# Values in overlapping strips, and constants and first position rows loaded a stage earlier, in a two-layer attention kernel

## The edit

Values are stored four times over, as one strip of 22 columns for each of the four patch columns, so that the 14x22 keys of a patch lie behind each other in DRAM. A step stores 8 pieces (4 strips, for even and for odd image rows) in place of one. A unit's values come in two loads, of 2x112 and 84 keys, and the cuts of the keys are 112, 112 and 84. Identity and mask of the window stage are loaded near the end of the first stage; the third group of keys is issued after the copy of the identity, and the queries of the next two groups wait for the first. The flash stage's first position queries (`qv`, `qh`) and 3584 of 4096 columns of its first position rows (`p`) are loaded during the tables stage.

```diff
@@ qkv_phase
-                sp.dma_start(rows(v_out, t * TOK), v_o[:, par].rearrange("p k h a d -> p k (h a d)")
-                             ).then_inc(stored[par], 16)
+                for i in range(across):
+                    left = min(max(i * WIN_X - 3, 0), cols - KEY_X)
+                    strip = v_strips[i, ds(t * WIN_Y, WIN_Y)].rearrange("(k f) c w -> f c k w", f=fold)
+                    for f in range(fold):
+                        sp.dma_start(strip[f], v_o[f * cols + left:f * cols + left + KEY_X, par].rearrange(
+                            "p k h a d -> p k (h a d)")).then_inc(stored[par], 16)
...
             load(steps - 1, 1)
+            consts.load(sp)
             for t in range(steps - 4, steps):
                 store(t, t % 2)
@@ WindowConstants (new)
+        self.mask = m.sb("mask", [P, 9, KEY_Y * KEY_X], F16)
+        self.ident = m.sb("id", [P, P])
+        self.loaded = m.sem("loaded")
+        ctx.callback(m.clear_semaphores)
+    def load(self, sp):
+        sp.dma_start(self.ident[:], self.identity).then_inc(self.loaded, 16)
+        sp.dma_start(self.mask[:], self.masks).then_inc(self.loaded, 16)
@@ window_phase
-    CUTS = ((0, 5), (5, 10), (10, 14))
+    WIDE = 112
+    CUTS = ((0, WIDE), (WIDE, 2 * WIDE), (2 * WIDE, NK))
...
-                for c, (r0, r1) in enumerate(CUTS):
-                    row = b * rows_ * cols + (top_of(y) + r0) * cols + left_of(x)
-                    sp.dma_start(v_sb[0:(r1 - r0) * KEY_X, u % VB, c], patch(v, row, (r1 - r0, KEY_X))
-                                 ).then_inc(v_in[u % VB], 16)
-
-            sp.dma_start(ident[:], identity).then_inc(const_in, 16)
+                top = b * rows_ + top_of(y)
+                keys = v_strips[x, top:top + KEY_Y].rearrange("r c w -> (r c) w")
+                sp.dma_start(v_sb[0:WIDE, u % VB, 0:2], keys[0:2 * WIDE].rearrange("(c p) w -> p c w", p=WIDE)
+                             ).then_inc(v_in[u % VB], 16)
+                sp.dma_start(v_sb[0:NK - 2 * WIDE, u % VB, 2], keys[2 * WIDE:NK]).then_inc(v_in[u % VB], 16)
+
             load_queries(sp, 0)
-            sp.dma_start(mask_sb[:], masks).then_inc(const_in, 16)
...
-            for g in range(3):
-                load_keys(act, g)
-            act.wait_ge(const_in, 32)
+            load_keys(act, 0)
+            load_keys(act, 1)
+            act.wait_ge(consts.loaded, 32)
             nc.scalar.activation(id_big[:], ident[:], ACT.Copy, scale=MASK_SCALE).then_inc(mask_made, 1)
+            load_keys(act, 2)
...
+            pool.wait_ge(q_first, 64)
             for g in range(1, QB):
                 load_queries(pool, g)
@@ FirstHead (new)
+        self.done = seq - TOK
+        self.qv = m.sb("qv", [P, 2, seq + 2], F16)
+        self.qh = m.sb("qh", [P, 2, seq + 2], F16)
+        self.p = m.sb("p", [P, 2, 2, seq + 2], F16)
+    def load_biased(self, sp, q_stored, q_tab):
+        for stored in q_stored:
+            sp.wait_ge(stored, 16 * (self.seq // TOK // 2))
+        for a in range(2):
+            sp.dma_start(self.qv[(1 - a) * HD:(2 - a) * HD, 0, 0:self.seq], q_tab[0, 4 + 2 * a, 0:HD, :]
+                         ).then_inc(self.q_in, 16)
+    def load_shared(self, sp, q_stored, q_tab):
+        for half, kind in ((0, 1), (1, 0)):
+            sp.dma_start(self.qh[half * HD:(half + 1) * HD, 0, 0:self.seq], q_tab[0, 4 * kind, 0:HD, :]
+                         ).then_inc(self.q_in, 16)
+    def load_places(self, sp, p_stored, p_tab):
+        for stored in p_stored:
+            sp.wait_ge(stored, 16 * (self.done // TOK))
+        for part in range(2):
+            for a in range(2):
+                sp.dma_start(self.p[a * HD:(a + 1) * HD, 0, part, 2:2 + self.done], p_tab[part, 0, 0:HD, 0:self.done]
+                             ).then_inc(self.p_in, 16)
@@ tables_phase
                 store(t)
+                if t == per_b + 1:
+                    ahead.load_biased(sp, q_stored, q_tab)
+                if t == per_b + 3:
+                    ahead.load_shared(sp, q_stored, q_tab)
+                if t == steps - 2:
+                    ahead.load_places(sp, p_stored, p_tab)
@@ flash_phase
-            for i in range(15):
+            for part in range(2):
+                for a in range(2):
+                    sp.dma_start(p_sb[a * HD:(a + 1) * HD, 0, part, 2 + ahead.done:2 + seq],
+                                 p_tab[part, 0, 0:HD, ahead.done:seq]).then_inc(p_in[0], 16)
+            for i in range(8, 15):
                 load_piece(0, i)
```

More of the change, by code:

```diff
@@ L128, in in_pairs, with qkv_phase @@
     step(steps - 1, steps // 2 - 1, 1, 1)
-def qkv_phase(nc, n_tok, seq, x, norm_w, w_qkv, rope, identity, qk_t, v_out):
+def qkv_phase(nc, n_tok, seq, cols, x, norm_w, w_qkv, rope, identity, qk_t, v_strips, consts):
     steps = n_tok // TOK
@@ L139, in qkv_phase @@
     ROW_UP = Q_SCALE
+    fold = P // cols
+    N_STORE = 16 * (2 + across * fold)
     assert Q_SCALE == V_SCALE
@@ L197, in _ @@
             for s in stored:
-                sp.sem_inc(s, 48)
+                sp.sem_inc(s, N_STORE)
             def load(t, par):
@@ L232, in _ @@
             for s in stored:
-                sp.wait_ge(s, 48 * (steps // 2 + 1))
+                sp.wait_ge(s, N_STORE * (steps // 2 + 1))
         @block.scalar
@@ L257, in step @@
                 act.wait_ge(qk_made, made(t))
-                act.wait_ge(stored[par], 48 * (i + 1))
+                act.wait_ge(stored[par], N_STORE * (i + 1))
                 for c in range(2):
@@ L388, with __init__, window_phase @@
 MASK_SCALE = 32768.0
-def window_phase(nc, batches, rows_, cols, qk_t, v, masks, identity, ctx_out):
+class WindowConstants:
+    def __init__(self, nc, ctx, masks, identity):
+        m = Mem(nc, ctx, "wc")
+        self.masks, self.identity = masks, identity
+        self.mask = m.sb("mask", [P, 9, KEY_Y * KEY_X], F16)
[5 more added lines that the diff above has]
+        sp.dma_start(self.mask[:], self.masks).then_inc(self.loaded, 16)
+def window_phase(nc, batches, rows_, cols, qk_t, v_strips, consts, ctx_out):
     bands, across = rows_ // WIN_Y, cols // WIN_X
@@ L424, in window_phase @@
         m = Mem(nc, ctx, "win")
-        mask_sb = m.sb("mask", [P, 9, NK], F16)
-        ident = m.sb("id", [P, P])
+        mask_sb, ident = consts.mask, consts.ident
         id_big = m.sb("id_big", [P, P], F16)
@@ L443, in window_phase @@
         o_ps = m.psum("o_ps", [P, 2, NH, 2, HD])
-        const_in, mask_made, t_cleared = m.sem("const_in"), m.sem("mask_made"), m.sem("t_cleared")
+        mask_made, t_cleared = m.sem("mask_made"), m.sem("t_cleared")
         q_in = [m.sem(f"q_in{p}") for p in range(QB)]
@@ L523, in turn @@
                         pe.wait_ge(pt_lo, 2 * (n - 1) + a + 1)
-                    for c, (r0, r1) in enumerate(CUTS):
-                        tr = nc.tensor.transpose(t_ps[0:(r1 - r0) * KEY_X, a, c * P:(c + 1) * P],
-                                                 p_sb[:, n % 2, a, r0 * KEY_X:r1 * KEY_X], ident[:])
+                    for c, (k0, k1) in enumerate(CUTS):
+                        tr = nc.tensor.transpose(t_ps[0:k1 - k0, a, c * P:(c + 1) * P], p_sb[:, n % 2, a, k0:k1], ident[:])
                     tr.then_inc(turned, 1)
@@ L531, in weigh @@
                 if n % 2 == 0:
-                    pe.wait_ge(v_in[u % VB], 48 * (u // VB + 1))
+                    pe.wait_ge(v_in[u % VB], 32 * (u // VB + 1))
                     if u >= 2:
@@ L538, in weigh @@
                     for x, width in ((0, 2 * HD), (1, HD)):
-                        for c, (r0, r1) in enumerate(CUTS):
-                            w = (r1 - r0) * KEY_X
+                        for c, (k0, k1) in enumerate(CUTS):
+                            w = k1 - k0
                             mm = nc.tensor.matmul(o_ps[:, u % 2, h].rearrange("p a d -> p (a d)")[:, 0:width],
@@ L546, in weigh @@
                 mm.then_inc(weighed, 1)
-            pe.wait_ge(const_in, 32)
+            pe.wait_ge(consts.loaded, 32)
             pe.wait_ge(mask_made, 1)
@@ L572, in low_part @@
                     dve.wait_ge(pt_hi, 2 * n + a + 1)
-                    nc.vector.tensor_tensor(pt[0:5 * KEY_X, n % 2, 1, a], t_ps[0:5 * KEY_X, a, 0:3 * P],
-                                            pt[0:5 * KEY_X, n % 2, 0, a], ALU.subtract).then_inc(pt_lo, 1)
+                    nc.vector.tensor_tensor(pt[0:WIDE, n % 2, 1, a], t_ps[0:WIDE, a, 0:3 * P],
+                                            pt[0:WIDE, n % 2, 0, a], ALU.subtract).then_inc(pt_lo, 1)
             def finish(u):
@@ L612, in high_part @@
                     act.wait_ge(turned, 2 * n + a + 1)
-                    nc.scalar.activation(pt[0:5 * KEY_X, n % 2, 0, a], t_ps[0:5 * KEY_X, a, 0:3 * P], ACT.Copy
+                    nc.scalar.activation(pt[0:WIDE, n % 2, 0, a], t_ps[0:WIDE, a, 0:3 * P], ACT.Copy
                                          ).then_inc(pt_hi, 1)
-            for g in range(3):
-                load_keys(act, g)
```

(48 more changed lines are left out.)

## The program it belongs to

```python
h = rope2d(rmsnorm(x, norm1_w))
qkv = h @ w_qkv                                  # split into q, k, v, heads of 64
kn, vn = gather(k), gather(v)                    # 7x7 neighbours of every token
logits = einsum('bxynd,bxynkd->bxynk', q, kn) / sqrt(64)
x = x + einsum('bxynk,bxynkd->bxynd', softmax(logits), vn) @ w_proj + b_proj
x = x + geglu(rmsnorm(x, norm2_w), ...)
t = layernorm(x as 4096 tokens)
q, k, v = t @ Wq + bq, t @ Wk + bk, t @ Wv + bv
p = positional_encoding @ Wpos
score = (einsum(q + u_bias, k) + rel_shift(einsum(q + v_bias, p))) / sqrt(256)
t = x + softmax(score) @ v @ Wout + bout
t = t + ffn(layernorm(t))                        # routed half of the tokens
```

## Where the time went without the edit

| what | us |
|---|---|
| median of 3 executions | 4961.74 (4957.35 to 4965.37) |
| profiled execution, its own time | 4956.73 |
| its span in the trace | 4954.9 |
| first stage (q, k, v) | 0 to about 226 |
| window stage | 226.7 to about 590 |
| tables stage, end | about 1081 |
| flash stage, first matmul | 1104.2 |

### Profiler output for the unedited kernel

The page is one execution under the profiler, slowest core; times in us unless marked ns, Lnnn a source line. Parts: engine busy times, 40 slices in busy tenths (PEclk is TensorE's granted clock), DMA queues, the critical chain, the costliest instruction groups (busy, mean ns, idle before and its releaser), DMA issues. The chain is left out here.

```text
span 4954.9 us, 111111 instructions
## 1 busy us (share of the span) xinstructions
PE 4606.1 (93%) x42376; PEld 3096.4 (62%) x42376; DVE 3868.0 (78%) x7469; ACT 3968.8 (80%) x5063; POOL 661.8 (13%) x740
## 2 busy tenths in 40 slices
PE   7788798769999999999999999999999999978996
PEld 4466566435666666666666666666666666656674
DVE  7588754856888888888888888888888888866676
ACT  3376544648999999999999999999999999964542
POOL 4245432530000000000000000000000000002110
PEclk9899899888999999999999999999999999999998
DMA  5666432779999999999999999999999999961112
GB/s 190 192 161 153 134 98 81 253 224 338 352 362 348 353 357 351 342 355 362 348 349 366 344 349 349 354 357 347 362 339 353 358 343 340 338 225 43 42 34 68
DMA packets 515737, 1364.34 MB, mean 275 GB/s; under 512 B 51840, under 2 KB 232960, under 8 KB 510144
## 3 DMA queue, kind: packets, MB, share of 16 engines
q1 hardware_dynamic: 488448, 1316.98, 75.5%
q0 software_dynamic: 18112, 32.56, 2.6%
q10 hardware_dynamic: 8704, 8.39, 0.8%
HBM read 707.53 MB, written 650.18 MB: 274 GB/s over the span
## 5 line engine op out<-in xcount | busy, mean ns | idle before, releaser
L2174 DVE TENSOR_TENSOR f_lo<-f_t_ps,f_hi 128x512 f16<-128x512 f32 x2048 | 1319.0, 686 | 362.9 <-ACT f_hi L2218 309.7
L2224 ACT ACTIVATE f_s<-f_s,f_neg_max 128x1024 f32<-128x1024 f32 x1024 | 1171.7, 1144 | 4.9 <-DVE f_neg_max L2167 4.9
L2212 ACT ACTIVATE f_g<-f_g_ps 128x1024 f32<-128x1024 f32 x1024 | 1050.1, 1025 | 101.3 <-PE f_g_ps L2071 61.2
L2116 PE MATMUL f_t_ps<-f_id,f_s 128*128 128x128 f32 x8192 | 1122.5, 280 | 9.4 <-DVE f_lo L2174 9.4
L2116 PEld LDWEIGHTS f_t_ps<-f_id,f_s 128*128 128x128 f32 x8192 | 874.7, 141 | 376.8 <-issue 296.7
L2218 ACT ACTIVATE f_hi<-f_t_ps 128x1024 f16<-128x1024 f32 x1024 | 1050.1, 1026 | 13.2 <-PE f_t_ps L2116 12.4
L2160 DVE CUSTOM_DVE_ANT_0 f_s<-f_s_ps,f_s,f_run_max 128x1024 f32<-128x1024 f32 x768 | 979.4, 1275 | 33.6 <-issue 21.2
L2064 PE MATMUL f_g_ps<-f_p,f_qv 128*128 128x512 f16 (+1 forms) x2240 | 617.6, 364 | 39.0 <-DMA f_qh<-q_tab 31.4
L2128 PE MATMUL f_o_ps<-f_v,f_hi 128*128 128x129 f16 x8192 | 650.8, 221 | 0.4 <-ACT f_hi L2218 0.4
L2098 PE MATMUL f_s_ps<-f_k,f_qc 128*128 128x512 f16 x2048 | 611.5, 380 | 28.0 <-DVE f_run_max L2160 26.9
L2128 PEld LDWEIGHTS f_o_ps<-f_v,f_hi 128*128 128x128 f16 x8192 | 563.4, 98 | 12.1 <-ACT f_hi L2218 0.5
(11 more groups left out here) (230 smaller groups left out, 5840.8 us busy)
## 6 DMA issues: line engine op xcount, KB each, us to landing
f_s<-g_tab SPq DMA_DIRECT2D x1024, 512.0 KB, 5.9
g_tab<-f_g SPq DMA_DIRECT2D x768, 512.0 KB, 4.7
g_tab<-f_g SPq DMA_DIRECT2D x256, 576.0 KB, 4.5
qk_t<-qkv_qk_o SPq DMA_DIRECT2D x32, 512.0 KB, 4.3
q_tab<-tab_qo SPq DMA_DIRECT2D x16, 1024.0 KB, 4.9
win_q<-qk_t POOLq DMA_DIRECT2D x60, 256.0 KB, 8.9
win_v<-v_rows SPq DMA_DIRECT2D x128, 110.0 KB
v_tab<-tab_vo SPq DMA_DIRECT2D x16, 516.0 KB, 3.6
```

Of the source, the lines that this page charges most:

```text
L2116: tr = nc.tensor.transpose(t_ps[:, k, :], s_sb[:, n % RING, k * P:(k + 1) * P], id_sb[:])
L2174: nc.vector.tensor_tensor(lo_sb[:, n % 2, ks], t_ps[:, ks], hi_sb[:, n % 2, ks], ALU.subtract).then_inc(lo_half, 1)
L2212: nc.scalar.activation(g_sb[:, c * CH:(c + 1) * CH], g_ps[:], ACT.Copy).then_inc(g_copied, 1)
L2224: nc.scalar.activation(s_sb[:, n % RING], s_sb[:, n % RING], ACT.Exp, bias=neg_max[:, t % 2:t % 2 + 1], scale=sc).then_inc(exped, 1)
```

## A guess before measuring

The three places changed were taken as bound by loads, not arithmetic. Terms -12 + 4 - 15 - 15 + 2 = -36 us against 4962 gave 4926 us, range 4906 to 4948.

## Timing with the edit

Faster: a run takes 0.86% less time than it did.

The changed kernel takes 4914.05 us (median of 6 executions, 4906.29 to 4924.07) against 4955.6 us for the kernel before (6 executions, 4948.87 to 4965.37): ratio 0.9914, 95% interval 0.9903 to 0.9925, 41.5 us less. The forecast was 4926 us, 4906 to 4948. Two executions at a much lower granted clock, 6345.31 us at 0.682 in the run with three loads of 110, 110 and 88 keys and 11054.96 us at 0.413 in the run with the values as rows again, are left out of ratios and medians, and the trace of the first is read for counts alone.

A forecast was written before the change was run, and what follows sets the result against it.

The forecast's parts named there:

- some 2 MB to wait for at the opening of the window stage: Window stage start: only first queries and two key groups awaited, landing 13 to 14 us after opening; 12 us less.
- the last value store, in eight pieces: End of the stage before the window stage: eight pieces instead of one hold back the last stores by about 4 us.
- 15 of the 24 us of waits for values: Inside the window stage: the same bytes in two loads a patch over 112 partitions save 15 us of TensorE's waits.
- begin its products 7 us after its first load: Attention (flash) stage start: four short loads remain, put at 7 us where 22.2 us passed before; 15 us less.
- 2 us for two more barriers: Two more sets of semaphores with their barriers: 2 us added.
- The slower way: First stage: strip stores at 1.64 us each exceed SyncE's idle time, 61 us more, about 4987 us; chance of slower 0.08.

## Afterwards

### Why the prediction was right on the whole, and where its terms missed

The main cause of the 41.5 us is that the value loads of the window stage became quick. With the values stored and loaded as rows again, and all else as in the changed kernel, it took 4944.2 us, 30 us more than the 4914.05. A patch's values used to be loaded as 5, 5 and 4 rows of 22 keys. Such a load took 987 ns to issue in the median, SyncE could not keep ahead, and TensorE waited 24.2 us for values. Now one load brings 2x112 keys, with an outermost count of 112 on both sides, and one brings 84; they issue in 313 and 486 ns, TensorE no longer waits for values, and the window stage takes 307.3 us from first score to last weighing where it took 334.2.

The outermost count is the number of items in the first dimension of a transfer's description, on its side in DRAM and on its side in SBUF; the old loads had 5 or 4 in DRAM and 110 or 88 in SBUF. The loads were slow because such a pair of counts has only a small common divisor. The number of loads and the run in DRAM are not the reason. With the same run loaded in three pieces of 115, 125 and 68 keys the kernel took 4958.0 us, as long as before; in three pieces of 110, 110 and 88 it took 4921.2; in three of 103, 103 and 102 it took 5375.5 (one execution), with a wait at each of the 64 patches. The Trainium skill's page "DMA: Bandwidth & Descriptors", in "Why a DMA increments its semaphore by 16 and not by 1", says that a transfer uses the largest number of engines, up to 16, that divides the outermost counts of both sides. That gives 5, 5 and 4 engines before; 16 and 14 after; 5, 5, 4 and 11, 11, 11 and 1, 1, 6 in the three runs. The measured times fall in that order, and the traces agree: beside the 308 packets of 1024 bytes of a patch SyncE's queue has 14.0 packets of 4 bytes before and 30.1 after, 14.0, 33.1 and 8.0 in the three runs, which are those sums (14, 30, 14, 33, 8).

The traces do not name the engine of a packet. An estimate from their packet times: before, the value rows fill 21.3% of the time of 16 engines, 3.4 engines' worth. On five engines that is 0.68 of each, and the other queues add 0.42 on the mean over all 16. Those five would be full (the sum is 1.1) while the mean of all reads 0.63 in this stretch. That the same five are meant each time is not shown.

Point by point:

- The forecast had some 2 MB to wait for at the opening of the window stage, 13 to 14 us, 12 us less. From the opening to the first score it was 13.2 us, 12.6 us less. But this is not a gain of its own, as the sum took it: with the values back as rows and the early constants kept, the first score started 12.5 us earlier and the stage ended 2.3 us earlier, and the waits for values rose from 24.2 to 35.6 us.
- The forecast had the last value store, in eight pieces, hold back the end of the first stage by 4 us. This is the step that failed. From the last store's issue to the next stage it was 2.7 us more (9.27 for 6.54), near what was forecast; but the stage had already lost 9.3 us by then. Together it is 12.0 us. The eight stores take 3.2 to 4.0 us of issue and stand ahead of the loads of a later step in SyncE's program, and ScalarE waits 22.5 us for the rope load where it waited 7.2. Issued ahead of the stores, the same loads are in time: waits of 7.4 us, the last stores 10.4 us earlier, 4908.4 us in all (ratio 0.9893, interval 0.9873 to 0.9912, which overlaps that of the changed kernel). The forecast had compared the added issue time with SyncE's idle time, 7.7 us a step, and priced nothing beyond the last step; room in the sum does not help a load that is issued behind the stores.
- The forecast let 15 of the 24 us of waits for values go away. All of them did, and the stage became 2.7 us shorter beyond that, 26.9 us in all. TensorE's granted clock went from 0.92 to 1.00 in the stretch from 410 to 500 us; that the 2.7 us come from it is likely and not shown. The forecast took the number of loads and the issue time as the price and had no reason for the slow issue.
- The forecast had the flash stage begin its products 7 us after its first load, 15 us less. It was 4.9 us after its opening, 17.6 us less (22.6 before; the forecast had counted 22.2 from the load behind the first). With these loads put back into the flash stage the kernel took 4930.1 us, ratio 0.9954.
- The forecast took 2 us for two more barriers. The barriers show nothing of the kind: from the last weighing of the window stage to the first load of the MLP it takes 11.6 us, 11.2 before. In their place the tables stage's last stores queue behind the early load of position rows: they take 0.7 to 2.8 us each to issue where 0.4 us is usual, and it is 10.5 us from the last store to the flash stage's opening, 4.3 before and 4.3 again with the early loads taken out.
- The slower way, strip stores at 1.64 us each, did not come: one costs 0.40 to 0.50 us. The 1.64 us belonged to value loads described as 5 or 4 rows and issued behind each other, not to small transfers.

The sum was -12 + 4 - 15 - 15 + 2 = -36 us. The traces have -12.6 + 12.0 - 26.9 - 17.6 + 6.2 = -38.9 us up to the flash stage's first products, and 41.5 us is measured. So the total is right partly by luck: two terms missed in opposite ways, by 8 and by 12 us. The forecast also started from 4962 us, the median of the first three executions, where six give 4955.6; counted from there its 36 us less would be 4920 us.

### What to carry to other kernels

When a queue issues without a pause and the DMA engines are not full on the mean, look at how each transfer is described: its outermost count on both sides, not only its bytes. Count a gain at the start of a stage only after asking what paces the stage; here 12.5 us of head start were worth 2.3 us while the value loads were slow. And when stores are added to a queue that also loads, put the loads of later steps ahead of them.

### What the runs showed of the hardware

- The same 308 rows of 1 KB of a patch differ by more than ten times in the median issue time of a load with the way they are cut: 313 ns for 2x112 rows (486 ns for the 84 beside them), 991 ns for pieces of 115, 125 and 68, 4554 ns for 103, 103 and 102.
- SyncE's queue shows packets of 4 bytes beside the rows of 1024 bytes, and their number is the sum of the loads' largest common divisors up to 16: 14.0 a patch for 5, 5 and 4 key rows and for 115, 125 and 68 keys, 30.1 for 2x112 and 84, 33.1 for 110, 110 and 88, 8.0 for 103, 103 and 102. With the last, one row of 1024 bytes at a time is in progress for 73% of the time; with 2x112 and 84, up to 23.
- The time of a DMA issue is not a fixed price. The same line took from 335 to 8844 ns in one kernel, with pieces of 115, 125 and 68 keys, and from 312 to 1687 ns in another, with 2x112. Which issues of a kernel are the long ones is not worked out here.
- The DMA share of the page is a mean over 16 engines: it read 0.65 while the value loads held the stage back, and 0.81 when they did not.
